# A graph kernel in which ScalarE lifts a group's logits before the last group's exponential

## The chip, the core and the metric

One core of a Trainium2 chip runs the whole program. The metric is device time in microseconds (us), median of several runs. Engines are named as the profile names them: PE is TensorE's matmul side and PEld its weight load, DVE is VectorE, ACT is ScalarE, POOL is GpSimd, SP is SyncE.

## What is computed

Two blocks over one graph of 3125 nodes, 128 features and 100000 edges sorted by destination, each with a residual and a layer norm behind it. The first block is a relational graph attention network of two layers, with a softmax over the edges of each destination node; the second is three graph convolutions with batch norms.

```python
def _rgat_layer(h, src, dst, edge_type, W, q, k, b):
    xw = jnp.einsum('nf,rfg->rng', h, W)
    out_j = xw[edge_type, src]
    out_i = xw[edge_type, dst]
    logits = jax.nn.leaky_relu((out_i @ q + out_j @ k)[:, 0], NEG_SLOPE)   # slope 0.2
    alpha = _segment_softmax(logits, dst, n)
    agg = jax.ops.segment_sum(alpha[:, None] * out_j, dst, num_segments=n)
    return agg + b
...
x = _layernorm(x + _L0_gnn_ref(x, ...))     # for l in 0, 1: h = relu(_rgat_layer(h, ...))
x = _layernorm(x + _L1_gnn_ref(x, ...))     # three convolutions
```

## The kernel before

After a preparation of about 90 us each of the two attention layers has a dense stage (all 25 blocks of 128 nodes times the weights, written to a table in memory) and then an edge loop; the convolutions follow from about 2343 us on. The edge loops take some 2200 of the 2826 us, and the change lies in them.

Edges are packed into groups of 256, all of one block of 128 destination nodes. Eight groups are a turn; each layer has 52 turns, 416 groups. In the text a group is even or odd by its place `k`, 0 to 7, in its turn. The softmax is the online kind: a running maximum per node, with the sums shrunk when it grows. For each group g:

- POOL gathers the 256 table rows of the group's source nodes by two indirect DMAs into `msg` (L561). The gathers of a turn are issued in four parts of two groups, each as soon as PE has summed the same two groups of the turn before.
- PE, `logits` (L1406, L1407, L1410): the raw logits of 128 nodes by 256 edges into `bank[k % 2]`; the last four matmuls (L1410) need the gathered rows.
- ACT, `lifts` (L1237): `lift` = relu(-0.8 x), which makes the leaky relu when it is added.
- DVE, `maximum` (L961, L964) and `new_maximum` (L973): logit = bank + lift with its maximum per node, and from it the new running maximum `neg_max`.
- ACT, `exps` (L1229, L1231): `prob` = exp(logit - maximum), and `shrink`, the factor for the old sums.
- PE, `turn_probs` (L1418): transposes `prob` into `bank[2 + k % 2]`; ACT, `move_probs` (L1242), copies it to `probT`.
- PE, `sums` (L1425): `probT` times `msg`; DVE, `accumulate` (L949): acc = acc * shrink + bank.

From the sixth turn of the first layer and the fourth of the second on, the same loops also count edges for the convolutions: 12 tiles a turn, each with two one-hots (L979, L981) and an update (L991) on DVE and one matmul (L1435) on PE. An even group carries two tiles' work ahead of and behind its maximum, an odd one a single tile.

Every engine runs its queue in the order of the code; semaphores join them. The orders per step of the loop are

- PE: logits(g), sums(g-2), a count, turn_probs(g-1)
- DVE: accumulate(g-2), count work, maximum(g), new_maximum(g), one-hots
- ACT: exps(g-1), lifts(g), move_probs(g-1), and once per turn `stage_rows` (L1211), which hands POOL its next indices.

At the start of each turn DVE and PE load the turn's block numbers into registers, in which time they start nothing. What ACT waits for is written into the helpers: exps waits for the new maximum of its group (`s.nd`) and for the transposes of the group before; lifts(g) waits for logits(g) from PE (`s.xd`) and for the maximum of g-2 (`s.ld`); move_probs waits for the transposes (`s.td`).

Of the kernel before, what the change touches and what calls it, by code (L numbers as in the profile page):

```python
# [43 lines left out]
def at_least(engine, semaphore, value):  # L44

    if isinstance(value, int) and value <= 0:
        return
    engine.wait_ge(semaphore, value)
# [7 lines left out]
def gnn_kernel(nc, x, src, dst, edge_type, W, att_q, att_k, bias,  # L56
# [54 lines left out]
    with ExitStack() as ctx:  # L111
# [1051 lines left out]
        def _(act):  # L1163
# [21 lines left out]
            for l in range(L):  # L1185
                s = LS[l]

                def move_block(b):
                    act.wait_ge(s.tr, b + 1)
                    at_least(act, s.mm, b - 1)  # L1190
                    act.activation(hTs[:, b % 2, :], bank[6][:, 0:P], ACT.Copy).then_inc(s.hts, 1)

                if l == 0:
                    move_block(0)
                for b in range(NB):
                    if l == 0 and b + 1 < NB:
                        move_block(b + 1)
                    act.wait_ge(s.mm, b + 1)
                    if b >= OUT_RING:
                        act.wait_ge(rows_stored[l][b % OUT_RING], 16 * (b // OUT_RING))  # L1200
                    act.activation(rows_out[:, b % OUT_RING, 0:R // 2, 0:F],
                                   bank[2 * (b % 2)][:, :].rearrange("p (r f) -> p r f", f=F), ACT.Copy).then_inc(s.eva, 1)
                    if l == 0:
                        act.activation(rows_out[:, b % OUT_RING, R // 2:R, 0:F],
                                       bank[2 * (b % 2) + 1][:, :].rearrange("p (r f) -> p r f", f=F), ACT.Copy).then_inc(s.eva, 1)
                    act.activation(rows_out[:, b % OUT_RING, :, F + 1], bank[4 + b % 2][:, R:2 * R], ACT.Copy).then_inc(s.eva, 1)
                    act.activation(ai[:, b, :], bank[4 + b % 2][:, 0:R], ACT.Copy).then_inc(s.eva, 1)
                rows_flat = row_col[:, :, :].rearrange("p g t -> p (g t)")

                def stage_rows(i):  # L1210
                    act.activation(stage[:, bass.ds((i % 2) * (2 * TURN), 2 * TURN)],  # L1211
                                   rows_flat[:, bass.ds(i * (2 * TURN), 2 * TURN)], ACT.Copy).then_inc(s.staged, 1)

                if l:
                    act.wait_ge(LS[l - 1].xd, NG)
                act.wait_ge(s_col, 2)
                stage_rows(0)
                act.wait_ge(s.ait, 1)
                for j in range(-(-NB // 8)):
                    nb = min(8, NB - 8 * j)  # L1220
                    act.activation(aiT[0:ROWS_RELATION, 8 * j:8 * j + nb, :],
                                   bank[j][0:ROWS_RELATION, :].bitcast(BF16)[:, 0:nb * P].rearrange("p (b f) -> p b f", f=P),
                                   ACT.Copy).then_inc(s.aits, 1)

                def exps(g, k):
                    m = k % 4
                    act.wait_ge(s.nd, g + 1)
                    at_least(act, s.td, g - 1)
                    act.activation(prob[:, k % 2, :], logit[:, k % 2, :], ACT.Exp, bias=neg_max[:, m:m + 1]).then_inc(s.pd, 1)  # L1229
                    at_least(act, s.ad, g - 3)  # L1230
                    act.activation(shrink[:, m:m + 1], neg_old[:, m:m + 1], ACT.Exp, bias=neg_max[:, m:m + 1],  # L1231
                                   scale=-1.0).then_inc(s.cd, 1)

                def lifts(g, k):
                    act.wait_ge(s.xd, g + 1)
                    at_least(act, s.ld, g - 1)
                    act.activation(lift[:, k % 2, :], bank[k % 2][:, 0:GROUP], ACT.Relu, scale=-0.8).then_inc(s.fd, 1)  # L1237

                def move_probs(g, k):
                    act.wait_ge(s.td, g + 1)  # L1240
                    at_least(act, s.ud, g - 1)
                    act.activation(probT[:, k % 2, :], bank[2 + k % 2][:, 0:GROUP], ACT.Copy).then_inc(s.ptd, 1)  # L1242

                def turn(i):
                    first = isinstance(i, int)
                    for k in range(TURN):
                        g = i * TURN + k
                        if not first or k >= 1:
                            exps(g - 1, (k - 1) % TURN)
                        lifts(g, k)  # L1250
                        if k == 0:
                            stage_rows(i + 1)
                        if not first or k >= 1:
                            move_probs(g - 1, (k - 1) % TURN)

                turn(0)
                with act.Fori(1, TURNS) as i:
                    turn(i)
                exps(NG - 1, TURN - 1)
                move_probs(NG - 1, TURN - 1)  # L1260
# [311 lines left out]
```

## Time and profile before

| what | us |
|---|---|
| median of 3 runs | 2829.23 |
| lowest and highest | 2827.68, 2831.7 |
| the profiled execution | 2828.13 |
| its span, first to last instruction | 2826.3 |
| outside of the span | 1.8 |
| mean granted TensorE clock, share of full speed | 0.938 |

| stage (us from the span's start) | length |
|---|---|
| edge loop of layer 0, about 91 to 1200 | 1109 |
| table of layer 1, about 1200 to 1266 | 66 |
| edge loop of layer 1, about 1266 to 2343 | 1077 |
| convolutions and norms, about 2343 to 2826 | 483 |

A row of a timeline reads: start, duration, engine, line, operation, output<-input, shape, count, and in brackets the idle time of the engine ahead of it with the instruction that ended it. A row of a grouping by line ends with busy time, mean ns of one, and the idle time ahead of these instructions with what ended it.

### The profile page before, as it was taken

What the parts mean: (1) busy time and instruction counts of PE and PEld (TensorE: products, weight loads), DVE (VectorE), ACT (ScalarE), POOL (GpSimd) and SP (SyncE); (2) the same over time, 40 slices, a digit from 0 to 9 for tenths busy, and PEclk for the clock granted to TensorE, in tenths of its full rate; (3) what the DMA queues carried; (4) which work ended last, traced back from release to release, by engine and by line L of the source; (5) the groups of instructions that cost most, each with busy time, mean ns of one, the idle gap of its engine ahead of it and who ended that gap; (6) DMA issues with size and microseconds to landing.
All of it is one profiled execution on the core that took longest, in us unless ns stands there. A gap on an engine that the chain in (4) does not pass through costs nothing.

```text
span 2826.3 us, 69993 instructions
## 1 busy us (share of the span) xinstructions
PE 2142.6 (76%) x13109; PEld 1669.1 (59%) x13110; DVE 1843.0 (65%) x8359; ACT 1259.2 (45%) x3766; POOL 1669.2 (59%) x1823
## 2 busy tenths in 40 slices
PE   5667777777777777786777677777777778999996
PEld 3466566665666666645666566666656655565554
DVE  6677777777777777758777777777777775010102
ACT  3445555555555555534555555555555554010001
POOL 3567777777777777737777777777777770000000
PEclk9779999999998998999999999999999999999998
DMA  5723444444444444464444444444444447747571
GB/s 198 220 69 100 119 117 118 115 118 116 116 119 115 116 117 113 121 225 115 116 116 118 116 118 119 117 115 114 119 115 117 118 117 333 293 196 316 235 311 58
DMA packets 269614, 411.58 MB, mean 146 GB/s; under 512 B 51788, under 2 KB 225670, under 8 KB 266488
## 3 DMA queue, kind: packets, MB, share of 16 engines
q1 hardware_dynamic: 209554, 291.70, 28.8%
q0 software_dynamic: 55440, 116.19, 17.6%
q10 hardware_dynamic: 4566, 3.04, 0.4%
q8 instruction: 24, 0.39, 0.1%
q14 instruction: 30, 0.25, 0.0%
HBM read 252.58 MB, written 158.16 MB: 145 GB/s over the span
## 4 chain that ended last, share of the span: by engine, by line
PE 30%; issue 23%; DVE 23%; DVEq 12%; ACT 8%; DMA 1%; POOL 0%; ACTq 0%; SPq 0%; POOLq 0%
PE bank L1507 14%; DVEq L876 6%; DVE oh_key L981 4%; DVE hT L961 4%; PE bank L1425 4%; PE bank L1410 3%; DVE neg_max L973 3%; ACT hT L1237 3%; ACT shrink L1231 3%; DVE running L991 3%; PE bank L1380 3%; PE bank L1418 2%; DVE here L961 2%; DVE oh_low L979 2%; ACT hT L1229 2%
## 5 line engine op out<-in xcount | busy, mean ns | idle before, releaser
L561 POOL DMA_INDIRECT msg<-table,stage x1664 | 1579.2, 949 | 620.8 <-issue 480.1
L1229 ACT ACTIVATE hT<-hT,neg_max 128x256 f32<-128x256 f32 x832 | 422.3, 508 | 852.5 <-DVE neg_max L973 836.0
L1418 PE MATMUL bank<-ident,hT 128*128 128x128 f32 x1664 | 377.5, 311 | 394.1 <-ACT hT L1229 389.8
L1425 PE MATMUL bank<-msg,hT 128*128 128x130 f32 x3328 | 598.3, 305 | 1.6 <-ACT hT L1242 1.6
L1410 PE MATMUL bank<-ident,msg 128*128 128x128 f32 x3328 | 558.1, 294 | 1.4 <-DMA msg<-table,stage 1.2
L949 DVE SCALAR_TENSOR_TENSOR acc<-acc,shrink,bank 128x130 f32 x832 | 286.7, 345 | 346.5 <-PE bank L1425 276.3
L1418 PEld LDWEIGHTS bank<-ident,hT 128*128 128x128 f32 x1664 | 183.9, 149 | 555.0 <-ACT hT L1229 547.1
L991 DVE SCALAR_TENSOR_TENSOR running<-running,keep,bank 128x200 f32<-128x200 f32 x1188 | 495.7, 417 | 9.5 <-PE bank L1435 0.7
L1410 PEld LDWEIGHTS bank<-ident,msg 128*128 128x128 f32 x3328 | 477.0, 206 | 18.3 <-DMA msg<-table,stage 3.1
L1425 PEld LDWEIGHTS bank<-msg,hT 128*128 128x128 f32 x3328 | 475.5, 205 | 3.1 <-ACT hT L1242 2.5
L961 DVE CUSTOM_DVE_ANT_0 hT<-bank,hT 128x256 f32<-128x256 f32 x832 | 349.1, 420 | 111.0 <-ACT hT L1237 106.8
L1507 PE MATMUL bank<-count_in,work 128*128 128x392 f32 x1200 | 397.0, 493 | 1.4 <-DVEq L1112 1.3
L1242 ACT ACTIVATE hT<-bank 128x256 f32<-128x256 f32 x832 | 319.9, 384 | 140.8 <-PE bank L1418 88.5
L981 DVE TENSOR_SCALAR oh_key<-iota_b,key_col 128x200 bf16<-128x200 bf16 x1188 | 341.8, 288 | 0.0
L979 DVE TENSOR_SCALAR oh_low<-iota_b,low_col 128x128 bf16<-128x128 bf16 x1188 | 337.9, 284 | 1.0 <-DVE neg_max L942 0.7
L1507 PEld LDWEIGHTS bank<-count_in,work 128*128 128x128 f32 x1200 | 228.0, 190 | 168.2 <-DVEq L1112 1.7
L1406 PE MATMUL bank<-erows,mask_w 128*128 128x256 bf16 x832 | 240.5, 289 | 108.9 <-DVE here L961 99.5
L1237 ACT ACTIVATE hT<-bank 128x256 f32<-128x256 f32 x832 | 303.1, 364 | 36.4 <-PE bank L1410 34.8
L1435 PE MATMUL bank<-oh_key,oh_low 128*128 128x200 bf16 x1188 | 244.8, 263 | 94.3 <-DVE running L991 94.3
L592 POOL TENSOR_TENSOR count_in<-count_in,ident 128x128 f32<-128x128 f32 (+7 forms) x96 | 35.0, 395 | 400.7 <-DMA count_in<-counts 400.7
L1096 DVE TENSOR_TENSOR hT<-bank,hN 128x392 f32<-128x392 f32 x24 | 13.6, 567 | 363.4 <-PE bank L1507 358.0
L1407 PE MATMUL bank<-erows,aiT 128*128 128x256 bf16 x832 | 240.6, 289 | 0.0
(257 smaller groups left out, 1643.2 us busy)
## 6 DMA issues: line engine op xcount, KB each, us to landing
counts<-running SPq DMA_DIRECT2D x1188, 100.0 KB
count_in<-counts SPq DMA_DIRECT2D x24, 4900.0 KB, 14.2
msg<-table,stage POOLq DMA_INDIRECT x1664
table<-rows_out SPq DMA_DIRECT2D x50, 520.0 KB, 2.8
erows<-edge_rows SPq DMA_DIRECT2D x208, 54.0 KB
edge_rows<-H SPq DMA_DIRECT2D x12, 512.0 KB, 4.9
Wsb<-in_L_gnn_W_dram ACTq DMA_DIRECT2D x2, 512.0 KB, 9.3
out_dram<-hN SPq DMA_DIRECT2D x2, 448.0 KB
```

The costliest lines, as they stand in the source:

```text
L561: pool.indirect_dma_start(msg[:, k, t, 0:width], None, source, bass.IndirectOffsetOnAxis(ap=stage[:, column:column + 1], axis=0),).then_in ...
L961: dve.tensor_tensor_reduce(logit[:, k % 2, :], bank[k % 2][:, 0:GROUP], lift[:, k % 2, :], 1.0, -3e38, ALU.add, ALU.max, here[:, m:m + 1]) ...
L979: dve.tensor_scalar(oh_low[:, place, :], iota_b[:, 0:P], low_col[:, bass.ds(t, 1)], None, ALU.is_equal).then_inc(s.oh, 1)
L981: dve.tensor_scalar(oh_key[:, place, :], iota_b[:, :], key_col[:, bass.ds(t, 1)], None, ALU.is_equal).then_inc(s.oh, 1)
L991: dve.scalar_tensor_tensor(running[:, j, :], running[:, (j - 1) % COUNT_RING, :], keep[:, bass.ds(sum(TL[:l]) + t, 1)], bank[6 + j % 2][:, ...
L1229: act.activation(prob[:, k % 2, :], logit[:, k % 2, :], ACT.Exp, bias=neg_max[:, m:m + 1]).then_inc(s.pd, 1)
L1237: act.activation(lift[:, k % 2, :], bank[k % 2][:, 0:GROUP], ACT.Relu, scale=-0.8).then_inc(s.fd, 1)
L1242: act.activation(probT[:, k % 2, :], bank[2 + k % 2][:, 0:GROUP], ACT.Copy).then_inc(s.ptd, 1)
L1410: ins = pe.matmul(there[:, t * P:(t + 1) * P], msg[:, k, t, F + 1:F + 2].to_broadcast([P, P]), ident[:, :], start=False, stop=(t == 1))
L1418: ins = pe.transpose(bank[2 + k % 2][:, t * P:(t + 1) * P], prob[:, k % 2, t * P:(t + 1) * P], ident[:, :])
L1425: ins = pe.matmul(bank[4 + k % 2][:, 0:ROW], probT[:, k % 2, t * P:(t + 1) * P], msg[:, k, t, :], start=(t == 0), stop=(t == 1))
L1507: ins = pe.matmul(bank[n % 2][:, 0:CHUNK].rearrange("p (w d) -> p w d", d=WINDOW), work[:, j, :], by_source[:, :, j, :], start=(j == 0), s ...
```

## The change

On ACT, in a turn's loop over its groups, `lifts(g, k)` moves from behind `exps(g - 1, ...)` to in front of it. The helpers, their waits and every other engine's order stay as they are.

```diff
                     for k in range(TURN):
                         g = i * TURN + k
+                        lifts(g, k)
                         if not first or k >= 1:
                             exps(g - 1, (k - 1) % TURN)
-                        lifts(g, k)
                         if k == 0:
                             stage_rows(i + 1)
                         if not first or k >= 1:
                             move_probs(g - 1, (k - 1) % TURN)
```

ACT at the start of a turn inside the loop, before. L1229 and L1231 are the exponentials of the last group (k = 7) of the turn before, L1237 with bank0 is the lift of group 0, L1211 hands over the indices, L1242 moves the probabilities of the last turn's group 7, and the second set belongs to group 0 and the lift of group 1.

```order
L1229 ACTIVATE hT<-hT,neg_max 128x256
L48 REGISTER_ALU
L1231 ACTIVATE shrink<-neg_old,neg_max 128x1
L1235 REGISTER_ALU
L48 REGISTER_ALU
L1237 ACTIVATE hT<-bank0 128x256
L1211 ISA x2
L1211 ACTIVATE stage<-row_col 128x16
L1242 ACTIVATE hT<-bank3 128x256
L1229 ACTIVATE hT<-hT,neg_max 128x256
```

The same place with the change:

```order
L1237 ACTIVATE hT<-bank0 128x256
L48 REGISTER_ALU
L1229 ACTIVATE hT<-hT,neg_max 128x256
L48 REGISTER_ALU
L1231 ACTIVATE shrink<-neg_old,neg_max 128x1
L1211 ISA x2
L1211 ACTIVATE stage<-row_col 128x16
L1242 ACTIVATE hT<-bank3 128x256
L1235 REGISTER_ALU
L1237 ACTIVATE hT<-bank1 128x256
```

The lift of the new turn's group 0 now stands ahead of the exponentials of the last turn's group 7, and so behind it in the queue are also the copy of indices and the move of group 7.

ACT at the end of a turn, before: the exponentials of group 5, the lift of group 6, the move of group 5; then the exponentials of group 6, the lift of group 7, the move of group 6.

```order
L1229 ACTIVATE hT<-hT,neg_max 128x256
L1231 ACTIVATE shrink<-neg_old,neg_max 128x1
L1235 REGISTER_ALU
L1237 ACTIVATE hT<-bank0 128x256
L1242 ACTIVATE hT<-bank3 128x256
L1229 ACTIVATE hT<-hT,neg_max 128x256
L1231 ACTIVATE shrink<-neg_old,neg_max 128x1
L1235 REGISTER_ALU
L1237 ACTIVATE hT<-bank1 128x256
L1242 ACTIVATE hT<-bank2 128x256
L1257 REGISTER_ALU
```

And with the change:

```order
L1237 ACTIVATE hT<-bank0 128x256
L1229 ACTIVATE hT<-hT,neg_max 128x256
L1231 ACTIVATE shrink<-neg_old,neg_max 128x1
L1242 ACTIVATE hT<-bank3 128x256
L1235 REGISTER_ALU
L1237 ACTIVATE hT<-bank1 128x256
L1229 ACTIVATE hT<-hT,neg_max 128x256
L1231 ACTIVATE shrink<-neg_old,neg_max 128x1
L1242 ACTIVATE hT<-bank2 128x256
L1257 REGISTER_ALU
```

Here the lift of group 7 (bank1) moved ahead of group 6's exponentials. The rows of DVE, PE, POOL and SP are the same in both kernels.

## Rows read from the trace of the kernel before

**Rows 1.** The page: busy time by engine, and group L1410.

```profile
PE 2142.6 (76%) x13109; PEld 1669.1 (59%) x13110; DVE 1843.0 (65%) x8359; ACT 1259.2 (45%) x3766; POOL 1669.2 (59%) x1823
...
L1410 PE MATMUL bank<-ident,msg 128*128 128x128 f32 x3328 | 558.1, 294 | 1.4 <-DMA msg<-table,stage 1.2
```

**Rows 2.** The waits: who waited for whom, total us, times, longest.

```profile
ACT hT L1229 <- DVE neg_max L973: 836.0, 816, 6.0
...
DVE hT L961 <- ACT hT L1237: 106.8, 354, 9.3
```

**Rows 3.** Groups by line of two steady stretches: 289.4 to 1179.6, then 1331.0 to 2320.4.

```profile
L961 DVE CUSTOM_DVE_ANT_0 hT<-bank,hT 128x256 f32<-128x256 f32 x344 | 144.4, 420 | 41.5 <-ACT hT L1237 39.8 <-issue 1.4
...
L961 DVE CUSTOM_DVE_ANT_0 hT<-bank,hT 128x256 f32<-128x256 f32 x384 | 161.1, 419 | 43.6 <-ACT hT L1237 42.0 <-issue 1.3
...
L561 POOL DMA_INDIRECT msg<-table,stage x770 | 727.4, 945 | 263.5 <-issue 228.5 <-PE bank L1425 35.0
```

**Rows 4.** Timeline, groups 4 to 6 of the 50th turn of layer 0.

```profile
1129.84 0.51 ACT L1229 ACTIVATE hT<-hT,neg_max 128x256 f32<-128x256 f32 x1 [0.88 <-DVE neg_max L973]
...
1130.40 0.44 PE L1418 MATMUL bank<-ident,hT 128*128 128x128 f32 x2 [0.59 <-ACT hT L1229]
1130.44 0.36 ACT L1237 ACTIVATE hT<-bank 128x256 f32<-128x256 f32 x1
...
1130.89 0.61 PE L1410 MATMUL bank<-ident,msg 128*128 128x128 f32 x4
1131.02 0.42 DVE L961 CUSTOM_DVE_ANT_0 hT<-bank,hT 128x256 f32<-128x256 f32 x1 [0.22 <-ACT hT L1237]
1131.34 0.69 PE L1425 MATMUL bank<-msg,hT 128*128 128x130 f32 x4
...
1131.93 0.51 ACT L1229 ACTIVATE hT<-hT,neg_max 128x256 f32<-128x256 f32 x1 [0.67 <-DVE neg_max L973]
...
1132.19 0.35 DVE L949 SCALAR_TENSOR_TENSOR acc<-acc,shrink,bank 128x130 f32 x1
...
1134.07 0.51 ACT L1229 ACTIVATE hT<-hT,neg_max 128x256 f32<-128x256 f32 x1 [0.71 <-DVE neg_max L973]
```

**Rows 5.** Timeline, that turn's end and the next turn's start; last, layer 1's end.

```profile
1134.29 0.34 DVE L949 SCALAR_TENSOR_TENSOR acc<-acc,shrink,bank 128x130 f32 x1
...
1135.25 0.42 DVE L961 CUSTOM_DVE_ANT_0 hT<-bank,hT 128x256 f32<-128x256 f32 x1 [0.28 <-ACT hT L1237]
...
1136.17 0.51 ACT L1229 ACTIVATE hT<-hT,neg_max 128x256 f32<-128x256 f32 x1 [0.68 <-DVE neg_max L973]
...
1136.40 0.71 PE L1410 MATMUL bank<-ident,msg 128*128 128x128 f32 x4
...
1137.23 0.39 ACT L1237 ACTIVATE hT<-bank 128x256 f32<-128x256 f32 x1 [0.36 <-PE bank L1410]
...
1137.51 0.21 ACT L1211 ACTIVATE stage<-row_col  x1
1137.57 0.38 PE L1418 MATMUL bank<-ident,hT 128*128 128x128 f32 x2
...
1139.28 0.35 DVE L949 SCALAR_TENSOR_TENSOR acc<-acc,shrink,bank 128x130 f32 x1 [2.77 <-PE bank L1425]
...
2338.51 0.42 DVE L961 CUSTOM_DVE_ANT_0 hT<-bank,hT 128x256 f32<-128x256 f32 x1 [0.27 <-ACT hT L1237]
```

**Rows 6.** Timeline in the 49th turn; three stretches, granted clock third from the end.

```profile
1124.39 1.06 PE L1410 MATMUL bank<-ident,msg 128*128 128x128 f32 x4
...
1125.50 0.51 ACT L1229 ACTIVATE hT<-hT,neg_max 128x256 f32<-128x256 f32 x1 [0.91 <-DVE neg_max L973]
...
1121.20:1125.00 3.80, 3.78 (x21) 3.56 (x22) 2.91 (x16) 2.15 (x7) 2.89 (x4) 0.60 0.41 107
1579.00:1599.10 20.10, 14.31 (x111) 11.97 (x110) 15.68 (x76) 11.01 (x34) 15.22 (x17) 1.00 0.44 122
1599.10:1620.40 21.30, 15.30 (x110) 12.98 (x109) 15.93 (x76) 10.96 (x34) 15.54 (x18) 0.92 0.41 111
```

## The prediction

> **What bounds the kernel now.** I read the page first. No engine is full: PE 76% busy, DVE 65%, ACT 45% [rows 1]. So the waits come next. ACT stands 836 us before its exponential until DVE has the new maximum, and DVE stands 106.8 us before its maximum until ACT has the lift [rows 2]. That second number is what the change aims at: ACT idles 0.7 to 0.9 us ahead of each exponential while the lift, whose input PE finished earlier, stands behind it.
>
> Then I cut the loops down to one turn of eight groups. 344 and 384 maxima are 43 and 48 turns [rows 3]; in 890.2 and 989.4 us these are 20.70 and 20.61 us each, 20.65 on the mean. Two limits lie close by. POOL needs 16 gathers of 0.945 us a turn and idles 228.5 us for its own issue ahead of 770 of them, 0.30 each [rows 3], so no turn can stay under 19.9 us. And DVE does nothing for 2.8 us at each turn's start while it loads registers [rows 5].
>
> The timeline tells which wait ends last inside a turn. From the exponential of even group 4 (1129.84): transposes at +0.56, next logits end at +1.66, sums end at +2.19, and `acc` starts at +2.35 (1132.19), 0.16 behind the sums; from there it is DVE's own work to the next even exponential at +4.23 [rows 4]. That `acc` has hardly any idle time noted, since the one-hots ahead of it end just then, but the distance of 0.16 to the sums is the same wherever DVE does wait for PE. I measured it in all counting turns: at k = 2, 4 and 6 the median is 0.16 to 0.17. **So the loop from one even group to the next is exponential, transposes, sums, acc, maximum. The lift is not in it.** The DVE wait for the lift, 0.22 there, comes in the odd group between [rows 4]; it runs beside PE's sums of the even group.
>
> **The change part by part.** It adds and removes no instruction; 832 lifts change place with 830 pairs of exponentials.
>
> (a) Odd groups 1, 3, 5. DVE's wait for the lift vanishes. It is 39.8 / 43 = 0.93 and 42.0 / 48 = 0.88 us a turn over four odd groups [rows 3]. Three of these four end at an `acc` that waits for the sums anyway, so about 0.65 us a turn only becomes a wait for PE. Where `acc` comes later than 0.16 behind the sums there is some gain: by the timeline up to 4 us over all turns, of which I take 2.
>
> (b) Odd group 7. Behind it comes no `acc` that waits for PE but the register load, and the next `acc` (1139.28) needs sums that end far earlier. The wait ahead of the maximum of group 7 is 0.28 here and 0.27 in the last turn [rows 5]; over the 96 counting turns (47 in layer 0, 49 in layer 1) it makes 24.8 us, 0.26 each. All of it shifts the turn's end. Gain 24.8 us.
>
> (c) What it adds: an exponential now stands behind the lift of the next group, and this behind PE's logits. From exponential to end of the next-but-one logits are 1.66 us, a waking ACT starts 0.12 later (1136.40 + 0.71 to 1137.23), and the instruction behind a lift starts 0.28 after it (1137.23 to 1137.51) [rows 4, 5]. So exponentials can follow each other at no less than 1.66 + 0.12 + 0.28 = 2.06 us. Now an odd one comes 2.09 behind the even one and the even one 2.14 behind the odd one [rows 4]; the median of the odd ones over all counting turns is 2.03. Odd exponentials thus don't come earlier although their maximum does, some come 0.03 later, and the `acc` of odd groups has 0.1 to 0.2 us to spare. Cost about nothing. No row shows an exponential right behind a lift: 0.28 is the nearest, with nothing to wait for, and the other end is 0.44, lift to move, where the move may still wait for PE. I take 0.28.
>
> (d) At half clock (c) bites. In the 49th turn of layer 0 the clock is 0.60 of full speed from 1121.2 to 1125.0, and the logits of group 3 end at 1124.39 + 1.06 = 1125.45; the exponential of group 2 starts at 1125.50 [rows 6]. Behind the lift it can start at 1125.45 + 0.12 + 0.28 = 1125.85, 0.35 late, and this one is even, on the loop. By the same subtraction 24 of the 96 turns lose something at k = 2, 0.11 to 0.42 us, together 5.7 us. All other even groups have room.
>
> (e) Turn's start. The exponential of group 7 (1136.17) must now wait for the lift of the next group 0 (1137.23) and starts at 1137.51. Queued behind it are `shrink`, the index copy and the move. The transposes come at 1137.51 + 0.56 = 1138.07 in place of 1137.57, and logits(1) and sums(7) 0.5 us later. DVE wants sums(7) only one group after 1139.28, so its 2.8 us of register load hide this; without that cover it would cost 0.5 x 96 = 48 us. POOL, whose last part of gathers waits for sums(7), may start it 0.5 us late, and loses nothing while it has waits (35.0 us in 48 turns [rows 3]) and PE none for gathered rows (1.2 us in all [rows 1]).
>
> (f) The turns without counts (five in layer 0, three in layer 1) are held by preparation work or by POOL: nothing.
>
> Sum: -24.8 - 2 + 5.7 = -21.1 us. Against the profiled execution's own 2828.1 that is 2807.0. The median stands 1.1 higher, so about 2808. The mean turn is then 20.65 - 0.22 = 20.43, above POOL's 19.9, so POOL takes nothing away.
>
> **Rivals.** *The clock gives more.* Turns of 20.1 us have a clock of 1.00, those of 21.3 have 0.92, and the stretch of half clock lies some 1 us behind the turn's first exponential, after PE has stood still [rows 6]. It comes in more than half of the turns. With the change PE's sums(7) end 0.5 us later and the first transposes come 0.26 earlier, so this standstill is shorter. If half of the drops vanish, the mean turn goes from 20.65 towards 20.3 before the 0.22: another 25 to 30 us, 2780. If all vanish POOL is the bound at 19.9 to 20.0, 0.65 to 0.7 x 96 = 65 us, 2763, the floor for every case. For it speaks that the standstill shrinks; against it that turns with and without a drop have the same standstill now, so its place in time decides. The Trainium skill ("TensorE: Matmul & The Clock Gate", on HAM oscillation) says that short idle spells between bursts of matmuls can put the array back to its slow clock; by this case's rows they do.
>
> *No gain.* The exponential behind a lift starts 0.44 after it. Then odd exponentials come 2.22 behind the even ones, not 2.03 to 2.10, the `acc` of group 5 (0.1 to spare) delays group 7's maximum by 0.1 or more, (b) shrinks to 0.14 x 96 = 13 us and (d) grows by 0.16 x 24 = 4: -13 + 10 = -3, 2825. The Trainium skill ("Perfetto Trace Analysis", section on the most-contended engine) holds that one should improve the engine with the highest occupancy; by that, a new order on ACT at 45% gives nothing, 2828. The rows speak against it in part: group 7's wait is on the path.
>
> *Slower.* The later transposes of group 7 break PE's work in a new place and the half clock comes in every turn in the bad position. Then even exponential 2 is held each time: 20.7 (the length of such turns) + 0.35 - 0.26 = 20.8, x 96 = 14 us over now, 2842; with 0.44 in place of 0.28 another 15, 2857. It turns to a loss once over 0.26 / 0.35 = 74% of the turns lose 0.35; now it is 25%.
>
> *All of the lift wait goes.* 0.9 x 96 = 86 us, cut by POOL to 65: 2763. It needs `acc` not to wait for the sums, which rows 4 deny.
>
> **How the numbers follow.** Forecast 0.50, with 2798 to 2819 for its own range ((a) 0 to 4, (d) 3 to 9, the clock some us). More by the clock 0.18, all of the wait 0.02, no gain 0.18, slower 0.12. Faster by over 0.2% (5.7 us, about what runs of this kernel can tell from no change): 0.50 + 0.18 + 0.02 = 0.70; within it 0.18; slower 0.12. The range, 8 in 10: 2778 to 2838; under it lies part of the clock case, over it most of the slower one.
>
> **What would show each step.** Right: DVE's wait for L1237 near zero; `acc` waits for L1425 grown by about 60 us; exponential 7 some 1.3 us later against DVE's last one-hots, its transposes 0.5 later; odd exponentials still 2.03 to 2.10 behind the even ones; L1229 waiting partly for L1237's inputs; turns at full clock 19.9 us. Wrong: even-to-even distances under 4.2 us at full clock (the lift was on the loop), a POOL without waits, or another share of turns at 0.92 of the clock.

## The result and the profile after

| | us |
|---|---|
| before, median of 4 runs | 2828.45 |
| changed, median of 4 runs (2763.96 to 2770.41) | 2767.27 |
| ratio, 95% interval | 0.9783 (0.9769 to 0.9797) |
| the profiled execution, its span | 2763.96, 2762.1 |

61 us less, where 20 were forecast and 2778 was the low end of the range. First the waits of the changed kernel (who waited for whom, total us, times, longest):

```profile
ACT hT L1237 <- PE bank L1410: 395.1, 752, 2.8
...
ACT hT L1229 <- DVE neg_max L973: 197.6, 315, 5.4
```

ACT's long wait has moved from the exponential (836 us [rows 2]) to the lift: it stands before the lift until PE has the logits, and what is left of the wait for the maximum is 198 us. The groups by line of two steady stretches, 308.6 to 1149.0 for DVE and 1340.8 to 2256.9 for POOL, answer to [rows 3]:

```profile
L961 DVE CUSTOM_DVE_ANT_0 hT<-bank,hT 128x256 f32<-128x256 f32 x336 | 140.3, 418 | 0.0
...
L561 POOL DMA_INDIRECT msg<-table,stage x733 | 693.2, 946 | 224.2 <-issue 211.7 <-PE bank L1425 12.5
```

In these stretches DVE doesn't wait for the lift any more. And POOL does nothing but gather: in 916.1 us it waits 12.5 for PE, where it waited 35.0 in 989.4 before. So the loops now run at POOL's pace. The timeline between an even and an odd group answers to [rows 4]:

```profile
1485.73 0.51 ACT L1229 ACTIVATE hT<-hT,neg_max 128x256 f32<-128x256 f32 x1 [0.20 <-DVE neg_max L973]
...
1486.79 0.61 PE L1410 MATMUL bank<-ident,msg 128*128 128x128 f32 x4
...
1487.44 0.38 ACT L1237 ACTIVATE hT<-bank 128x256 f32<-128x256 f32 x1 [0.28 <-PE bank L1410]
...
1487.72 0.50 ACT L1229 ACTIVATE hT<-hT,neg_max 128x256 f32<-128x256 f32 x1
...
1488.08 0.35 DVE L949 SCALAR_TENSOR_TENSOR acc<-acc,shrink,bank 128x130 f32 x1 [0.19 <-PE bank L1425]
```

The odd exponential (1487.72) stands right behind the lift, 0.28 us after its start, and 1.99 behind the even one. The `acc` of the even group comes 2.35 behind its exponential, as before, and now shows the wait for PE that was hidden in [rows 4]. The turn's end and the next one's start, ACT then PE, answer to [rows 5]:

```profile
1493.49 0.50 ACT L1229 ACTIVATE hT<-hT,neg_max 128x256 f32<-128x256 f32 x1
...
1495.06 0.69 PE L1425 MATMUL bank<-msg,hT 128*128 128x130 f32 x4
1495.92 0.26 PE L1435 MATMUL bank<-oh_key,oh_low 128*128 128x200 bf16 x1 [0.18 <-DVE running L991]
1497.55 0.44 PE L1418 MATMUL bank<-ident,hT 128*128 128x128 f32 x2 [1.37 <-ACT hT L1229]
```

The same place on PE before the change:

```profile
1117.70 0.69 PE L1425 MATMUL bank<-msg,hT 128*128 128x130 f32 x4
1119.60 0.26 PE L1435 MATMUL bank<-oh_key,oh_low 128*128 128x200 bf16 x1 [1.21 <-DVE running L991]
1121.22 0.44 PE L1418 MATMUL bank<-ident,hT 128*128 128x128 f32 x2 [1.37 <-ACT hT L1229]
```

Before, PE stood still for 1.21 and 1.37 us with one short matmul between; now it is 0.18 and 1.37, since sums(7) end later and DVE comes back sooner. The stretches view with the granted clock third from the end, 46 steady turns of layer 1 (before the change, then after):

```profile
1374.50:2322.30 947.80, 692.12 (x4968) 582.91 (x4968) 727.92 (x3496) 505.32 (x1518) 696.04 (x737) 0.95 0.43 117
```

```profile
1336.30:2252.50 916.20, 683.28 (x4969) 560.54 (x4968) 723.41 (x3496) 520.34 (x1518) 692.29 (x732) 0.97 0.44 121
```

To count the half-clock stretches I went through the timeline of 89 steady turns (43 of layer 0, 46 of layer 1) and marked where an L1406 matmul takes 0.42 us and not 0.27. They lie in two places: some 1 to 4 us behind the turn's first exponential, called **early** here, or 15 to 19.5 us behind it, at the turn's end, called **late**. A turn is **clean** when neither touches it. The length given for clean turns is their median.

| 89 steady turns | mean turn, us | clean turn, us | early | late |
|---|---|---|---|---|
| before | 20.65 | 20.14 | 44 | 14 |
| changed | 19.96 | 19.82 | 11 | 14 |

The mean turn lost 0.69 us. The clean turn lost only 0.32; the rest goes with the early stretches, which became rare. (Single turns come out below POOL's pace of 20.0, 16 gathers at 1.25 us, because POOL works ahead: in the stretch of 46 turns above it issued 732 gathers where the turns use 736.) Over the program: 6.8 us are gained before the sixth turn of layer 0, 63.5 in the loops and table behind it, and the convolutions take 6.1 more (489.8 for 483.7). With the span of 2826.3 and 2762.1 that makes the 64.2 of the two profiled executions.

### The profile page after: what moved, and what is told of

It reads as the page before. It is cut to its first block, busy times and chain, and to the rows that moved or that the text cites. A ratio compares the mean times of both kernels' runs of the same rounds, so it can differ in the third digit from the quotient of the medians.

```text
span 2762.1 us, 69891 instructions
## 1 busy us (share of the span) xinstructions
PE 2118.5 (77%) x13109; PEld 1610.3 (58%) x13110; DVE 1832.4 (66%) x8359; ACT 1292.2 (47%) x3766; POOL 1669.8 (60%) x1823
## 4 chain that ended last, share of the span: by engine, by line
PE 36%; DVE 20%; issue 18%; DVEq 14%; ACT 6%; POOL 3%; DMA 3%; SPq 0%; ACTq 0%; POOLq 0%
PE bank L1507 14%; DVEq L876 8%; PE bank L1410 5%; ACT hT L1229 5%; PE bank L1425 5%; PE bank L1418 4%; DVE oh_key L981 3%; PE bank L1380 3%; DVE running L991 3%; POOL msg L561 3%; DVE hT L961 2%; DVE neg_max L973 2%; DVE oh_low L979 2%; DMA msg<-table,stage 1%; DVE acc L949 1%
## 5 line engine op out<-in xcount | busy, mean ns | idle before, releaser
L1425 PE MATMUL bank<-msg,hT 128*128 128x130 f32 x3328 | 574.2, 296 | 1.6 <-ACT hT L1242 1.6
L1410 PE MATMUL bank<-ident,msg 128*128 128x128 f32 x3328 | 542.5, 287 | 6.4 <-DMA msg<-table,stage 5.3
L1418 PEld LDWEIGHTS bank<-ident,hT 128*128 128x128 f32 x1664 | 170.9, 143 | 615.9 <-ACT hT L1229 547.7
L1237 ACT ACTIVATE hT<-bank 128x256 f32<-128x256 f32 x832 | 319.6, 384 | 425.4 <-PE bank L1410 395.1
L1229 ACT ACTIVATE hT<-hT,neg_max 128x256 f32<-128x256 f32 x832 | 418.1, 503 | 210.7 <-DVE neg_max L973 197.6
L1410 PEld LDWEIGHTS bank<-ident,msg 128*128 128x128 f32 x3328 | 457.7, 199 | 29.8 <-DMA msg<-table,stage 16.4
L1242 ACT ACTIVATE hT<-bank 128x256 f32<-128x256 f32 x832 | 319.5, 384 | 292.8 <-PE bank L1418 286.9
L1425 PEld LDWEIGHTS bank<-msg,hT 128*128 128x128 f32 x3328 | 452.7, 197 | 2.5 <-ACT hT L1242 2.5
L979 DVE TENSOR_SCALAR oh_low<-iota_b,low_col 128x128 bf16<-128x128 bf16 x1188 | 345.0, 290 | 1.0 <-DVE neg_max L942 0.7
L1406 PE MATMUL bank<-erows,mask_w 128*128 128x256 bf16 x832 | 234.0, 281 | 109.6 <-DVE here L961 99.6
L1435 PE MATMUL bank<-oh_key,oh_low 128*128 128x200 bf16 x1188 | 237.3, 255 | 19.3 <-DVE running L991 17.7
L1407 PE MATMUL bank<-erows,aiT 128*128 128x256 bf16 x832 | 234.2, 281 | 0.0
```

The lines of the kernel that those rows point to most:

```text
L979: dve.tensor_scalar(oh_low[:, place, :], iota_b[:, 0:P], low_col[:, bass.ds(t, 1)], None, ALU.is_equal).then_inc(s.oh, 1)
L1410: ins = pe.matmul(there[:, t * P:(t + 1) * P], msg[:, k, t, F + 1:F + 2].to_broadcast([P, P]), ident[:, :], start=False, stop=(t == 1))
L1418: ins = pe.transpose(bank[2 + k % 2][:, t * P:(t + 1) * P], prob[:, k % 2, t * P:(t + 1) * P], ident[:, :])
L1425: ins = pe.matmul(bank[4 + k % 2][:, 0:ROW], probT[:, k % 2, t * P:(t + 1) * P], msg[:, k, t, :], start=(t == 0), stop=(t == 1))
```

## The experiments

Theory A: group 7's wait is the only lift wait on the path, and the rest of the gain is the clock, down to POOL's floor. Rivals: all lift waits are on the path; the turn's length alone decides on the clock; the extra gain has nothing to do with PE's standstill.

### One part of the reordering at a time

ACT's loop with a condition, which was `k == 7`, `k == 0`, `k != 0` and `k in (1, 3, 5)`:

```diff
+                        if k == 7:
+                            lifts(g, k)
                         if not first or k >= 1:
                             exps(g - 1, (k - 1) % TURN)
-                        lifts(g, k)
+                        if not (k == 7):
+                            lifts(g, k)
```

Group 7 alone:

> Only the lift of a turn's group 7 goes ahead of the last group's exponentials; the other seven orders are those of before. Theory A (the change gains 0.26 us a turn at group 7, and the larger rest by fewer stretches of half clock, down to POOL's floor of 19.95 us a turn): the wait of 0.26 us goes in each counting turn, about 25 us less than before, 2803, and the share of turns with a stretch of half clock may move either way by the turn's new length, so 2785 to 2808. Theory B (all four lift waits of a turn lie on the path, 0.9 us): a quarter of the gain, 2813. Theory C (the clock rose because the turn got shorter, whatever the shape of PE's standstill): about 2765 to 2785.

Group 0 alone:

> Only the lift of a turn's group 0 goes ahead of the exponentials of the last turn's group 7. No lift wait of DVE is removed. Theory A, with the clock changed by the shape of PE's standstill at the turn's start (group 7's transposes and sums 0.5 us later): few stretches of half clock, turns near 20.1 to 20.2 us in place of 20.65, 2780 to 2795. Theory B (the lift waits are the path): no gain, 2828, or slower, as exponential 7 comes 1.3 us later. Theory C (the turn's length decides on the clock): 2828 within 6.

All but group 0:

> The lift goes ahead of the exponentials for groups 1 to 7, but not for group 0, so all of DVE's lift waits go while exponential 7 stays where it was before and PE's standstill at the turn's start keeps its shape. Theory A with the standstill's shape deciding on the clock: about 25 us from group 7 and as many half-clock stretches as before, 2800 to 2808. Theory B: all waits gone, as the full change, 2765. Theory C: about 2765 to 2785, with few half-clock stretches.

Groups 1, 3 and 5:

> The lift goes ahead only for groups 1, 3 and 5. Theory A: DVE's 0.65 us of waits a turn turn into waits for PE's sums, gain 0 to 4 us, 2825 to 2829. Theory B: 0.65 us a turn, 62 us, cut by POOL's floor to about 2768 to 2775.

| lift first for | ratio (95%) | mean turn | clean turn | early | late |
|---|---|---|---|---|---|
| group 7 | 0.9972 (0.9959 to 0.9985) | 20.48 | 19.71 | 73 | 6 |
| group 0 | 0.9973 (0.9959 to 0.9987) | 20.49 | 20.10 | 29 | 3 |
| groups 1 to 7 | 0.9955 (0.9938 to 0.9971) | 20.47 | 19.76 | 56 | 14 |
| groups 1, 3, 5 | 0.9984 (0.9972 to 0.9995) | 20.48 | 20.11 | 25 | 50 |
| all (the change) | 0.9783 (0.9769 to 0.9797) | 19.96 | 19.82 | 11 | 14 |

The clean turns say which waits are on the path. Group 7 alone takes it from 20.14 to 19.71, groups 1, 3 and 5 leave it at 20.11, group 0 at 20.10. "All lift waits count" falls with that, and so does "a quarter of the gain each". In the timeline of the kernel with group 7 alone, DVE:

```profile
1501.01 0.34 DVE L949 SCALAR_TENSOR_TENSOR acc<-acc,shrink,bank 128x130 f32 x1
1501.61 0.41 DVE L961 CUSTOM_DVE_ANT_0 hT<-bank,hT 128x256 f32<-128x256 f32 x1
1505.62 0.35 DVE L949 SCALAR_TENSOR_TENSOR acc<-acc,shrink,bank 128x130 f32 x1 [2.81 <-issue]
```

From `acc` to the maximum of group 7 it is 0.60 us, for 0.96 in [rows 5]; the turn's last interval is 4.61 for 4.99.

The 19.71 of group 7 alone rests on 16 clean turns only. That the step is 0.36 is seen in all 96 counting turns: the median from `acc` to this maximum goes from 0.96 to 0.60, in this kernel as in the changed one.

But the times don't add up: 0.3% for group 0 and 0.5% for groups 1 to 7, and all together 2.2%. All four part changes have the same mean turn, 20.47 to 20.49, whatever their clean turn is. The same stretches, layer 1, for group 7 alone, then group 0, all but 0, and 1, 3, 5:

```profile
1362.40:2304.40 942.00, 710.24 (x4968) 606.91 (x4968) 729.04 (x3497) 510.51 (x1518) 694.64 (x736) 0.92 0.44 118
```

```profile
1365.30:2308.80 943.50, 687.18 (x4968) 567.97 (x4967) 724.70 (x3497) 499.92 (x1518) 695.83 (x737) 0.97 0.42 117
```

```profile
1359.20:2299.60 940.40, 701.98 (x4962) 590.88 (x4963) 721.37 (x3497) 525.45 (x1517) 696.37 (x737) 0.93 0.43 118
```

```profile
1365.70:2306.40 940.70, 696.82 (x4968) 595.65 (x4968) 724.26 (x3496) 521.43 (x1518) 694.37 (x736) 0.93 0.43 118
```

Where the chain got shorter, the granted clock fell, 0.95 to 0.92 and 0.93, with 73 and 56 early stretches for 44: the gain at group 7 was eaten by half clock. For groups 1, 3 and 5 it fell to 0.93 too, with an unchanged clean turn; there 50 turns have a late stretch. Where only the standstill changed (group 0), the clock rose to 0.97, yet 29 early stretches remain. My expectations here were off: A had 2803 for group 7 alone, and 2816 came; it had 2780 to 2795 for group 0 alone, and 2817 came; it had 2800 to 2808 for groups 1 to 7 and 2825 to 2829 for 1, 3 and 5, and 2811 and 2822 came. Neither the turn's length alone nor the standstill's shape alone brings the 61 us.

PE's idle time ahead of the turn's last count, 1.21 us in the rows of before, has a median of 1.16 there, 0.79 with group 7 alone, 0.51 with group 0 alone and 0.23 in the changed kernel; the second part of the standstill is 1.37 in all four. The early stretches are 44, 73, 29 and 11. So a shorter standstill doesn't by itself mean fewer of them, and why both orders together leave so few is not shown by these runs.

### Filling PE's standstill

Six matmuls of the identity onto itself, once a turn, into columns of bank 4 that nobody reads, behind the count of k = 1 and ahead of the transposes that wait for the turn's first exponential:

```diff
+                        if not whole and k == 1:
+                            for _ in range(6):
+                                pe.matmul(bank[4][:, GROUP:GROUP + P], ident[:, :], ident[:, :], start=True, stop=True)
```

In the kernel before:

> The kernel before, with six extra 128x128 matmuls of the identity onto itself in each turn of the loops, into a part of a bank that nobody reads, placed where PE stands still and waits for the turn's first exponential. If PE's standstill brings the half clock (theory A), the stretches behind a turn's first exponential become rare and most turns take the clean turn's 20.1 us: 2770 to 2790, with no order changed. If the half clock has another cause (theory R), the extra work only adds: 2820 to 2840.

0.9837 (0.9820 to 0.9853): 46 us less with PE doing more and no order touched. PE's timeline of one turn, the six at 1512.82 (twelve passes):

```profile
1512.73 0.26 PE L1435 MATMUL bank<-oh_key,oh_low 128*128 128x200 bf16 x1 [1.27 <-DVE running L991]
1512.82 1.53 PE L1469 MATMUL bank<-ident 128*128 128x128 f32 x12
```

The clean turn stays at 20.15, the mean turn goes from 20.65 to 20.18, early stretches from 44 to none, late ones from 14 to 18. So the early stretches need the standstill ahead of the first exponential, and they cost the kernel before 0.47 us a turn, 45 us in all. The run shows it: no order was touched, and the clean turn is as long as before.

In the changed kernel:

> The changed kernel with the same six extra matmuls a turn. Its turns are at POOL's floor of 19.95 us with few half-clock stretches already, so theory A expects 2758 to 2768; against the kernel before with the same matmuls some 0.15 x 96 = 15 to 20 us less, since POOL cuts the 0.36 us of group 7. Theory R: slower than the changed kernel, 2768 to 2785.

0.9808 (0.9787 to 0.9829), mean turn 20.05, clean turn 19.99, early none, late 31. There is no gain here; the changed kernel, with 11 early stretches, had nearly all of it, and POOL's 20.0 a turn stands in the way of more. Theory A had 2758 to 2768 and missed. The 2775.56 lies in the range of theory R, but R, by which the half clock has another cause than the standstill, is denied by the run before this one.

With the lift first for group 7 alone, and for groups 1 to 7:

> The lift goes ahead only for group 7, and the six extra matmuls a turn fill PE's standstill ahead of the first exponential. If the full change is nothing but group 7's wait (0.36 us start to start) and fewer half-clock stretches behind the first exponential, the two together take the turn from 20.65 to POOL's floor, 19.95 to 20.05 us: a ratio of 0.978 to 0.981 to before, like the changed kernel with and without these matmuls. If the lifts of groups 0 to 6 matter by themselves: 0.983 or more.

> The lift goes ahead for groups 1 to 7, with the six extra matmuls a turn. It had 0.9955 without them, with 56 of 89 steady turns in half clock behind the first exponential. If only the clock held it back: 0.978 to 0.981. If the order at group 0 gives something beside the clock: 0.985 to 0.995.

0.9795 (0.9766 to 0.9824) and 0.9800 (0.9774 to 0.9826), mean turns 20.00 and 20.02, early none in both. **Group 7's lift and a filled standstill together give the change's time, within the noise.** By the clean turns of the part changes (20.10 for group 0, 20.11 for 1, 3 and 5, and 19.76 for groups 1 to 7 beside 19.71 for 7 alone) the order at group 0 gives nothing but the clock, and groups 1 to 6 give nothing.

### POOL's floor

One gather less a turn, so that a half of group 3's rows are old ones:

```diff
-                        for t in range(2):
+                        for t in range(1 if k == 3 else 2):
...
+                    if k == 3:
+                        pe.wait_ge(gathered[k], 16 * TURNS * l + 16 * (i + 1))
+                    else:
-                    pe.wait_ge(gathered[k], loads + 32 * (i + 1))
+                        pe.wait_ge(gathered[k], loads + 32 * (i + 1))
```

(The text of the expectation calls it the fourth group; it is k = 3.)

> The changed kernel with 15 in place of 16 gathers a turn (half of the fourth group's rows are left as they were, so part of the sums is computed from old rows), which lowers POOL's floor to 18.7 us. If POOL bounds the changed kernel, its turns fall towards their own chain's 19.7 us plus what half-clock stretches bring back: 2740 to 2765, and POOL's waits for L1425 come back. If POOL is no bound: 2767 within 4.

0.9715 (0.9692 to 0.9737), by the ratios some 19 us below the changed kernel; the two profiled executions differ by 8 (2762.1 and 2754.4). The mean turn is 19.85, 0.11 shorter. POOL's waits for PE come back:

```profile
POOL msg L561 <- PE bank L1428: 167.0, 211, 5.4
```

With the six matmuls as well:

> Both at once on the changed kernel: six extra matmuls at the standstill and 15 gathers a turn (part of the sums from old rows). With neither POOL nor the half clock in the way, theory A expects the chain's own turn of 19.70 to 19.75 us: about 2740. Without a bound by POOL or by the clock: 2767.

0.9823 (0.9792 to 0.9854): slower than without the matmuls, not faster; A had about 2740, and 2785.56 came. One turn of it in the stretches view:

```profile
2100.00:2120.40 20.40, 16.80 (x122) 14.20 (x120) 15.47 (x77) 11.32 (x33) 14.10 (x16) 0.92 0.43 115
```

Early stretches none, but late ones in 61 of 89 turns, from some point on in every turn: the half clock moved to the other standstill, at the turn's end. So I filled that one too, with four more matmuls behind k = 7's transposes:

> The changed kernel with 15 gathers a turn (part of the sums from old rows), six extra matmuls at the first standstill and four more at the other one, at the turn's end where PE loads its registers. With the first six alone 61 of 89 turns had a half-clock stretch 15 to 18 us behind the first exponential, and the mean turn was 20.20 us. If PE's standing still brings these too, they become rare and the turn falls to the chain's own 19.75 us: 0.968 to 0.971 of before. If not: 0.98 and more.

0.9713 (0.9689 to 0.9738). No half-clock stretch in any of the 89 turns, mean turn 19.81, clean turn 19.80; in layer 1 the clock is 1.00:

```profile
1326.20:2241.00 914.80, 767.36 (x5889) 650.09 (x5888) 726.40 (x3496) 520.66 (x1518) 652.16 (x691) 1.00 0.45 118
```

This is the changed chain by itself, with neither half clock nor POOL in its way. The kernel before, with 15 gathers and the six matmuls:

> The kernel before with the six extra matmuls and 15 in place of 16 gathers a turn (part of the sums from old rows). Its own chain of 20.15 us a turn is longer than POOL's 19.95, so POOL's floor has nothing to give back: 0.983 to 0.985, as with 16 gathers. If POOL took part in the bound of the kernel before: 0.975 or less.

0.9848 (0.9823 to 0.9873), against 0.9837 with 16 gathers; mean turn 20.17. POOL had no part in the bound before. Its chain by itself is 20.14 to 20.18.

Per turn, then, as differences of measured means: from 20.65, less 0.47 for the early half clock (20.18), less 0.37 for the shorter chain (19.81; 0.02 of it are late stretches, by the clean turns of 20.15 and 19.80), plus 0.15 to the changed kernel itself (19.96). Of this last term 0.11 goes when POOL has one gather less (19.85), and the rest falls to the half-clock stretches that are left. The 0.69 times 96 is 66 us; with about 7 gained ahead of the counting turns and 6 lost behind the loops it makes 67, where the two profiled executions differ by 64. No version beats the changed kernel while all the rows are gathered: 0.9795 to 0.9808 lie at or above its 0.9783.

## Why the prediction was wrong

The direction was right; the time, 2808, and the range, down to 2778, were not. By its own steps:

- **What bounds the kernel.** Held. The loop from even group to even group goes by the sums, `acc` stays 0.16 behind them at k = 2, 4 and 6 in both kernels, and the lift is not in it.
- **(a) Groups 1, 3, 5.** Held: 0 to 4 us were foreseen; the clean turn moved by 0.03 us, 3 us over 96 turns.
- **(b) Group 7.** The mechanism was right and the term too small: 24.8 us, 0.26 a turn, where start to start it is 0.36, 35 us. I added up the idle times in brackets. But DVE starts its next instruction before the last one's row has ended: with nothing to wait for, the maximum starts 0.34 behind the start of a 0.42 us `running` update. The missing 0.08 to 0.09 was waiting time counted as busy. The Trainium skill ("Perfetto Trace Analysis", section on the per-instruction lifecycle) says that an ACT or DVE row ends with the acknowledgement of its writes, while the next instruction may start its fetch before; these rows agree.
- **(c) Exponential behind the lift.** 0.28 from lift to exponential held to the digit (1487.44, 1487.72). ACT woke 0.04 us after the logits (1486.79 + 0.61 to 1487.44), not 0.12, which holds at a turn's first lift only, so that odd exponentials follow at 1.98 where 2.06 was worked out, and 2.03 before.
- **(d) Exponentials held at half clock.** Priced at 5.7 us. It fell away with the early stretches themselves: 11 turns of 89 have one.
- **(e) Turn's start.** Held: exponential 7 comes 1.24 us later against its `acc` (3.12 for 1.88), its transposes 0.5 later, and DVE's register load hides it.
- **(f) Turns without counts.** Nothing was foreseen; 6.8 us were gained ahead of the sixth turn of layer 0. Part of this is run-to-run: the `acc` of that turn's first group starts at 229.1 here and at 231.6 to 232.3 in four other kernels with the full order, at 236.0 in before and at 234.4 and 233.3 in two others with its order. By which wait the rest comes was not tried.
- **The step that failed: the sum left the clock as it was.** It went from 20.65 to 20.43 a turn as if the early stretches stayed, and so left POOL out of the bound as well. The runs showed 19.96: the early stretches fell from 44 to 11 of 89 turns, a cost of up to 0.47 us a turn, and POOL became the bound. The rival "the clock gives more" named the mechanism, PE's shorter standstill, and priced its full form well (2763, with POOL as the bound), but got 0.18, and only half of it entered the range. The row with 1.00 and 20.1 us beside 0.92 and 21.3 [rows 6] had the full price of 0.5 us a turn in it, twice the term on which the forecast rested. A cost of that size that the change touches belongs into the range in full. The reason that it gave against this rival, that turns with and without a drop stand still alike, was sound as far as it went: with group 7 alone the standstill is shorter and the early stretches are more. Two of the prediction's own signs of being wrong came: a POOL almost without waits (12.5 us in 916.1), and another share of turns at half clock.
- **Rivals.** "No gain" and "slower" needed 0.44 from lift to exponential or half clock in every turn; neither came. "All of the lift wait goes" gave 2763, near the result, by the wrong reason: the orders of 1, 3 and 5 alone leave the turn where it was. The prediction took the rule of the Trainium skill ("Perfetto Trace Analysis", section on the most-contended engine) to improve the engine with the highest occupancy, and reasoned from it that a new order on ACT, 45% busy, gives nothing. That step doesn't follow: the wait that the new order took away was one of DVE (65% busy), and it was worth 0.36 us a turn.

## What to carry to other kernels

Find the loop in which the last wait lies, by the distance of each start to what releases it, and count only the waits in that loop; one of four lift waits was in it here. Take the size of a wait from start to start, not from the idle time in brackets. And where PE stands still once a turn and the granted clock is under 1.00, price the half clock by turns with and without it, put its full price into the range, and try a few idle matmuls in the gap: six a turn gave 1.6% here with the order untouched.

## What the runs showed of the hardware that was not expected

- Half clock came behind two standstills of 1.2 and 1.4 us with one short matmul between them, in 44 of 89 turns; in the other 45 no early stretch followed. With matmuls in the second it never came there. The Trainium skill ("TensorE: Matmul & The Clock Gate", on what is actually happening) says that activity releases the throttle; filling the gap agrees with that.
- A shorter chain can come with more half clock: 73 early stretches with group 7's lift alone, for 44. In the four part changes, clean turns of 19.71, 19.76, 20.10 and 20.11 us all ended at a mean of 20.47 to 20.49. Why the mean settles there was not settled by these runs; that it does is in all four traces.
- Filling one standstill can move the half clock to the next: late stretches went from 23 to 61 of 89 turns (19.85 to 20.20 us a turn) when the six matmuls came on top of 15 gathers, and to none when both standstills were filled.
- The convolutions behind the loops took 483.7 us in the profiled execution of before and 489.8 in that of the changed kernel, with the same code; in the other profiled executions looked at it was 484.3 to 490.3, without a link to the change.
